# Silu writes into PSUM, and VectorE instead of GpSimd makes the lower halves of the MLP's inner layer and of the normed tokens

## The chip, the cores and the metric

The kernel runs on the 8 cores of one Trainium2 chip. Each core takes 4 of the 32 images and exchanges nothing with the others. The metric is the device time of the slowest core, in microseconds. The change concerns operands, engines and order alone; input, output and the division of the work stay as they are.

## The reference

The input x is 32 images of 96 channels and 56 x 56 pixels. Two blocks follow one another:

```python
x = x + _L0_conv_ref(_gn(x), ...)    # a depthwise circular convolution over the rows, 56 taps
x = x + _L1_conv_ref(_gn(x), ...)    # linear attention in parallel with an MLP, then a projection
# _L1_conv_ref, with xs = the tokens (pixels) x 96 channels
xn = (xs - mu) / jnp.sqrt(var + EPS) * ln_g + ln_b
mid = jax.nn.silu(xn @ fc1_w + fc1_b) @ fc2_w + fc2_b
q, k, v = (xs @ qkv_w), split into 8 heads of 12;  q and k divided by their norms
attn = jnp.einsum('bhld,bhle->bhde', k, v)
o = 0.5 * v + 1.0 / math.pi * jnp.einsum('bhld,bhde->bhle', q, attn)
o = o / jnp.linalg.norm(o, axis=-1, keepdims=True) + mid
out = o @ proj_w + proj_b
```

The MLP widens 96 channels to 384 (the inner layer) and goes back to 96. `_gn` normalises groups of 3 channels over a whole image.

## The kernel before, in words

**Tiles.** A tile is 448 tokens: 4 chunks of 112. An image has 7 tiles, a core 28. The second block runs in a loop over slots s = 0 to 27 (`for s in range(NT)` in each engine's program), software-pipelined by constant lags: slot s normalises tile s (`to_tokens`, `token_stats`, `token_scale`, `to_channels`, `xn_out`), makes q, k, v and the first MLP product of tile s-1 (`qkv`, `fc1`, `silu`, `upper_hidden`, `lower_hidden`), the second MLP product of tile s-2 (`fc2`, `mid_add`), and keys and attention sums of tile s-2 (`attend`, `accumulate`). From slot 9 on it also queries the tile 9 slots back (`query`, `mix`, `mix_sums`), and one slot later that tile's output is transposed (`out_to_channels`), copied (`oT_out`), projected (`proj`) and added to x (`finish`). After the loop a tail written out by hand finishes the last tiles. Convolution steps of the first block are placed in numbered gaps of the slots (`fill(k)`): many in slots 0 to 3, two transposes with their additions and statistics in each of slots 6 to 8, one of each in slots 12 to 18, and none in 9 to 11 and 19 to 26 beside the small steps of a group norm.

**Split numbers.** TensorE multiplies in fp32r. To keep precision, operands are split: the upper half is the value rounded to fp32r by a copy on ScalarE (`xn_hi`, `hid_hi`), the lower half is the value minus the upper half (`xn_lo`, `hid_lo`). A product is then three matmuls (`split_product`, L670 to L672): upper weights by lower values, upper by upper, lower by upper.

**The inner layer before.** `fc1(n, m)` puts 128 x 448 numbers into one of the two banks p_hid0 and p_hid1, by turns, for m = 0, 1, 2. ScalarE's `silu` (L1247) reads the bank and writes hid in SBUF; `upper_hidden` (L1254) copies hid to hid_hi; `lower_hidden` (L445) subtracts the two, both in SBUF. m = 0 is VectorE's (after `mid_add`), m = 1 and 2 are GpSimd's, at the end of its slot. The bank is free as soon as silu has read it (`fc1` waits for s_silu).

**The normed tokens before.** ScalarE's `xn_out` reads the bank p_ch twice: to xn in SBUF (L1222, the query needs it) and to xn_hi (L1224). GpSimd's `rest_of_xn` (L1390) makes xn_lo from xn and xn_hi in SBUF. The bank p_ch is also the place of `out_to_channels` (L740), which waits until xn_hi has been read out of it (s_xn_hi).

**Order.** Each engine runs its list strictly in order, and semaphores tie them together. The order on VectorE in a slot is: token_stats with roots 4 and 5 between, roots 6, roots 7, qk_sums 0, token_scale, mid_add, lower_hidden 0, qk_sums 1, mix, mix_sums, roots 0, accumulate, roots 1, roots 2, finish, roots 3. The roots are eight small steps of an inverse square root on 112 x 96 numbers in SBUF (L1016 step 0, L1021 steps 1 and 4, L1023 steps 2 and 5). `to_tokens(s+1)` on TensorE (L656) waits for `accumulate` (L1043), because both use the bank p_tok. `fc2(n, 0)` waits for `finish`, because the projection and fc2 share the bank p_out. The order on GpSimd is: token_rstd (L1381), mix_scale (L451), key_norms (L1409), query_norms, key_scale (L1424), rest_of_xn (L1390), value_scale (L1431), lower_hidden 1 and 2 (L445).

## Time and profile before

| | |
|---|---|
| median of 3 runs | 454.58 us (452.17 to 456.42) |
| the profiled execution | 453.86 us |
| its slowest core (core 3) | span 452.0 us, mean granted TensorE clock 0.902 |
| the eight cores' spans | 442.5 to 452.0 us |
| TensorE (PE) busy | 380.5 us, 84% |
| VectorE (DVE) busy | 368.0 us, 81% |
| ScalarE (ACT) busy | 267.0 us, 59% |
| GpSimd (POOL) busy | 244.8 us, 54% |
| DMA | 13.26 MB, mean 29 GB/s |

The 1.9 us between the profiled time and the span lie before the first and after the last instruction. "Busy" is time inside an instruction; an instruction that has started and is held up by another engine counts as busy. The first block takes the first 90 us or so, the loop over slots lasts from about 93 to 411 us, the tail to 452 us.

### The profile page before, as it was taken

How to read it: one execution, taken by the hardware profiler on the slowest of the kernel's cores; microseconds unless marked ns; L12 is line 12 of the kernel's file. 1: busy time of each engine (PE TensorE's matmuls, PEld its weight loads, DVE VectorE, ACT ScalarE, POOL GpSimd, SP SyncE). 2: the span in 40 equal slices, each digit the busy share in tenths (PEclk: the TensorE clock that was granted, in tenths of full speed). 3: DMA queues.
4: the chain of work that ended last, by engine and by line, in shares of the span. 5: the costliest groups of instructions: out<-in, count | busy, mean ns of one | idle time of the engine just before them, and what ended most of it. 6: DMA issues, size and time to landing. Idle time of an engine off the chain costs nothing.

```text
span 452.0 us, 8603 instructions; the slowest of 8 cores (442.5 to 452.0 us)
## 1 busy us (share of the span) xinstructions
PE 380.5 (84%) x2881; PEld 306.5 (68%) x2881; DVE 368.0 (81%) x917; ACT 267.0 (59%) x607; POOL 244.8 (54%) x330
## 2 busy tenths in 40 slices
PE   5779988889669777887989998999898888888896
PEld 1556777768567666776767776777677676776852
DVE  6475677649998999776889999999889889899576
ACT  1466484248466565654757776777577577765232
POOL 0243120024756756446577776777777767776423
PEclk9566999899898898766989999999899899999699
DMA  8995000000000000000000000200000030000006
GB/s 184 218 179 120 3 4 1 1 1 1 2 1 0 2 1 1 0 0 2 1 0 2 1 1 1 91 18 1 2 0 2 1 106 4 1 3 0 1 1 213
DMA packets 3335, 13.26 MB, mean 29 GB/s; under 512 B 1228, under 2 KB 2316, under 8 KB 2604
## 3 DMA queue, kind: packets, MB, share of 16 engines
q1 hardware_dynamic: 3292, 12.72, 11.6%
q8 instruction: 23, 0.38, 0.4%
q14 instruction: 20, 0.16, 0.1%
HBM read 7.91 MB, written 4.82 MB: 28 GB/s over the span
## 4 chain that ended last, share of the span: by engine, by line
PE 47%; DVE 18%; issue 17%; ACT 9%; POOL 5%; DMA 2%; SPq 1%; POOLq 0%; ACTq 0%; DVEq 0%
PE p_out L670 5%; PE p_out L671 4%; PE p_out L672 4%; DVE y L1016 4%; PE p_ch L551 3%; DVE x L949 3%; PE p_tok L656 3%; PE p_qkv L670 3%; PE p_qkv L671 3%; PE p_qkv L672 3%; DVE gn_st_mid L908 2%; PE p_hid L672 2%; PE p_hid L670 2%; PE p_hid L671 2%; PE p_hid L624 2%
## 5 line engine op out<-in xcount | busy, mean ns | idle before, releaser
L1240 ACT ACTIVATE first<-p_qkv 112x192 f32<-112x192 f32 x112 | 36.6, 327 | 67.4 <-PE p_qkv L672 65.5
L1381 POOL TENSOR_TENSOR ln_r<-ln_ve,pool_k 112x4 f32<-112x4 f32 x28 | 28.2, 1008 | 73.1 <-DVE ln_ve L979 73.1
L445 POOL TENSOR_TENSOR hid_lo<-hid,hid_hi 128x448 fp32r<-128x448 f32 x55 | 63.1, 1165 | 0.6 <-ACT hid_hi L1254 0.5
L1254 ACT CAST hid_hi<-hid 128x448 fp32r<-128x448 f32 x84 | 48.1, 574 | 25.3 <-PE p_out L672 24.5
L1247 ACT ACTIVATE hid<-p_hid,b 128x448 f32<-128x448 f32 x84 | 53.4, 636 | 10.8 <-PE p_hid L672 8.4
L670 PE MATMUL p_out<-hid_lo,w_2p_hi 128*96 128x448 f32 x84 | 37.4, 445 | 14.4 <-issue 14.4
L1390 POOL TENSOR_TENSOR xn_lo<-xn,xn_hi 96x448 fp32r<-96x448 f32 x28 | 32.2, 1150 | 28.3 <-ACT xn_hi L1224 28.3
L656 PE MATMUL p_tok<-const,xs 96*112 96x96 f32 x112 | 15.8, 269 | 30.3 <-DVE a_acc L1043 23.3
L656 PEld LDWEIGHTS p_tok<-const,xs 96*112 96x112 f32 x112 | 10.9, 143 | 43.7 <-issue 43.7
L1016 DVE SCALAR_TENSOR_TENSOR y<-ss,seed 112x96 int32<-112x96 int32 (+1 forms) x31 | 39.4, 1271 | 0.7
L670 PE MATMUL p_qkv<-w_qkv_lo,xn_hi 96*112 96x288 f32 x112 | 38.2, 341 | 0.3 <-POOL xn_lo L1390 0.3
L672 PE MATMUL p_qkv<-w_qkv_hi,xn_lo 96*112 96x288 f32 x112 | 35.7, 319 | 0.0
L671 PE MATMUL p_qkv<-w_qkv_hi,xn_hi 96*112 96x288 f32 x112 | 35.7, 318 | 0.0
L1241 ACT COPY first<-p_qkv 112x192 f32<-112x192 f32 x112 | 35.4, 316 | 0.0
L671 PE MATMUL p_out<-hid_hi,w_2p_hi 128*96 128x448 f32 x84 | 35.0, 416 | 0.0
L670 PE MATMUL p_hid<-xn_lo,w_hi 96*128 96x448 f32 x84 | 34.6, 412 | 0.0
L551 PE MATMUL p_ch<-idle 128*128 128x512 bf16 x89 | 32.1, 471 | 2.9 <-DMA const<-in_consts 1.6
L995 DVE TENSOR_REDUCE ss<-first 112x32 f32<-112x384 f32 x56 | 30.6, 547 | 4.7 <-ACT first L1241 4.5
L672 PE MATMUL p_out<-hid_hi,w_2p_lo 128*96 128x448 f32 x84 | 34.4, 409 | 0.0
L1021 DVE TENSOR_TENSOR y_t<-y 112x96 f32<-112x96 f32 (+1 forms) x62 | 34.0, 549 | 0.2
L451 POOL TENSOR_TENSOR shared<-shared,y 112x384 f32<-112x384 f32 x27 | 23.6, 878 | 16.1 <-DVE y L1031 16.1
L672 PE MATMUL p_hid<-xn_hi,w_lo 96*128 96x448 f32 x84 | 32.0, 381 | 0.0
(171 smaller groups left out, 1095.5 us busy)
## 6 DMA issues: line engine op xcount, KB each, us to landing
x<-in_x SPq DMA_DIRECT2D x3, 1176.0 KB, 20.4
out<-x SPq DMA_DIRECT2D x3, 1176.0 KB, 6.3
shared<-in_circ SPq DMA_DIRECT2D x2, 1176.0 KB
out<-x SPq DMA_DIRECT2D x7, 168.0 KB, 2.9
x<-in_x SPq DMA_DIRECT2D x3, 336.0 KB, 5.9
hid<-in_fc_w SPq DMA_DIRECT2D x2, 144.0 KB, 6.5
const<-in_consts SPq DMA_DIRECT2D x1, 208.0 KB, 6.5
x<-in_x SPq DMA_DIRECT2D x1, 168.0 KB, 7.6
```

The lines of the kernel that those rows point to most:

```text
L445: ops.tensor_tensor(hid_lo[:, m], hid[:, m], hid_hi[:, m].bitcast(F32), ALU.subtract).then_inc(s_hid_lo[m], 1)
L551: pe.matmul(dst[:], idle[:, 0:128], idle[:], start=True, stop=True)
L656: mm = pe.transpose(p_tok[0:TOK, C * k:C * k + C], xs[:, n % 2, TOK * k:TOK * k + TOK], ident[0:C, 0:C])
L670: pe.matmul(dst, l_hi, r_lo, start=first, stop=False)
L671: pe.matmul(dst, l_hi, r_hi, start=False, stop=False)
L672: return pe.matmul(dst, l_lo, r_hi, start=False, stop=last)
L1016: dve.scalar_tensor_tensor(out=yr.bitcast(I32), in0=part.bitcast(I32), scalar=-0.5, in1=seed[:, used], op0=ALU.mult, op1=ALU.add).then_inc ...
L1021: dve.tensor_tensor(y_t[:, used], yr, yr, ALU.mult).then_inc(s_newton, 1)
L1240: nc.scalar.activation(sqr[:, k, :], src[0:TOK, 0:2 * C], ACT.Square, scale=ROOT_SCALE)
L1241: nc.scalar.copy(kv[:, n % 2, k, :], src[0:TOK, C:3 * C]).then_inc(s_kv, 1)
L1247: nc.scalar.activation(hid[:, m], p_hid[(HM * n + m) % 2][:, 0:TILE], ACT.Silu, bias=b_1[:, m:m + 1]).then_inc(s_silu, 1)
L1254: nc.scalar.copy(hid_hi[:, m], hid[:, m]).then_inc(s_hid_hi, 1)
```

## The change

- `silu` writes its result back into the bank that it reads, and no longer into hid. `upper_hidden` reads the bank.
- `lower_hidden` is VectorE's alone and reads the bank and hid_hi. In a slot s: m = 0 where it stood, m = 1 after the second qk_sums (ahead of mix), m = 2 at the very end of the slot. GpSimd's two are gone.
- `rest_of_xn` is VectorE's, right behind mix, and reads the bank p_ch instead of xn. GpSimd's is gone.
- Waits follow: `fc1` waits until the lower half of the bank's previous content has been made (s_hid_lo) instead of for silu; `to_channels` and `out_to_channels` wait for s_xn_lo instead of s_xn_hi; the tail's `proj_bank_free` waits for the three s_hid_lo.
- In the tail the hidden steps of the last two tiles are VectorE's in the same way.

```diff
--- before.py
+++ after.py
@@ -438,11 +438,13 @@
         def part_count(g, p):
             return CONV_PARTS * g + p + 1
 
-        def lower_hidden(eng, ops, n, m):
-
-            if due(n):
-                eng.wait_ge(s_hid_hi, HM * n + m + 1)
-                ops.tensor_tensor(hid_lo[:, m], hid[:, m], hid_hi[:, m].bitcast(F32), ALU.subtract).then_inc(s_hid_lo[m], 1)
+        def hid_bank(n, m):
+
+            return p_hid[(HM * n + m) % 2]
+
+        def hid_bank_before(n, m):
+
+            return divmod(HM * n + m - 2, HM)
 
         def mix_scale(eng, ops, n, scaled_by):
 
@@ -659,7 +661,7 @@
             def to_channels(n):
                 if due(n):
                     pe.wait_ge(s_norm, n + 1)
-                    wait(pe, s_xn_hi, n)
+                    wait(pe, s_xn_lo, n)
                     wait(pe, s_oT_sb, queried_before(n - 1))
                     for k in range(CH):
                         mm = pe.transpose(p_ch[0:C, TOK * k:TOK * k + TOK], xn_t[:, C * k:C * k + C], ident[0:TOK, 0:TOK])
@@ -720,9 +722,10 @@
 
             def fc1(n, m):
                 if due(n):
-                    wait(pe, s_silu, HM * n + m - 1)
+                    n_before, m_before = hid_bank_before(n, m)
+                    wait(pe, s_hid_lo[m_before], n_before + 1)
                     h, r = slice(128 * m, 128 * m + 128), n % SPLIT_RING
-                    split_product(p_hid[(HM * n + m) % 2][:, 0:TILE], w_1_hi[:, h], w_1_lo[:, h],
+                    split_product(hid_bank(n, m)[:, 0:TILE], w_1_hi[:, h], w_1_lo[:, h],
                                   xn_hi[:, r], xn_lo[:, r]).then_inc(s_fc1, 1)
 
             def out_to_channels(n):
@@ -731,7 +734,7 @@
                 else:
                     pe.wait_ge(s_ohat_last, 1)
                 if n < TAIL:
-                    pe.wait_ge(s_xn_hi, done(qa_slot(n) + 2))
+                    pe.wait_ge(s_xn_lo, done(qa_slot(n) + 2))
                 else:
                     pe.wait_ge(s_oT_sb, n - 1)
                     if oT_bank(n) is p_tok:
@@ -767,7 +770,8 @@
                 if proj_bank(n) is p_qkv1 and n == TAIL + len(TAIL_PROJ_BANKS) - 1:
                     pe.wait_ge(s_fin, TAIL)
                 elif n < TAIL + len(TAIL_PROJ_BANKS):
-                    pe.wait_ge(s_silu, HM * NT)
+                    for lowered in s_hid_lo:
+                        pe.wait_ge(lowered, NT)
                 else:
                     pe.wait_ge(*finished(n - len(TAIL_PROJ_BANKS)))
 
@@ -1054,6 +1058,20 @@
                 dve.tensor_tensor(o_sb[:, n % O_RING], query_bank(n)[0:TOK, 0:CH * C], v_q[:, n % VQ_RING, :],
                                   ALU.add).then_inc(s_o, 1)
 
+            def lower_hidden(n, m):
+
+                if due(n):
+                    dve.wait_ge(s_hid_hi, HM * n + m + 1)
+                    dve.tensor_tensor(hid_lo[:, m], hid_bank(n, m)[:, 0:TILE], hid_hi[:, m].bitcast(F32),
+                                      ALU.subtract).then_inc(s_hid_lo[m], 1)
+
+            def rest_of_xn(n):
+
+                if due(n):
+                    dve.wait_ge(s_xn_hi, n + 1)
+                    r = n % SPLIT_RING
+                    dve.tensor_tensor(xn_lo[:, r], p_ch[0:C, 0:TILE], xn_hi[:, r].bitcast(F32), ALU.subtract).then_inc(s_xn_lo, 1)
+
             def mid_add(n):
 
                 if due(n):
@@ -1092,11 +1110,13 @@
                 fill(3)
                 mid_add(s - LAG_FC2)
                 fill(4, 5)
-                lower_hidden(dve, nc.vector, s - LAG_QKV, 0)
+                lower_hidden(s - LAG_QKV, 0)
                 qk_sums(s - LAG_QKV, 1)
+                lower_hidden(s - LAG_QKV, 1)
                 fill(6)
                 for n in queried(s):
                     mix(n)
+                rest_of_xn(s)
                 fill(7, 8)
                 for n in queried(s):
                     mix_sums(n)
@@ -1111,6 +1131,8 @@
                         finish(n)
                 fill(11)
                 roots(s - LAG_QKV, (3,))
+                if s < NT - 1:
+                    lower_hidden(s - LAG_QKV, 2)
 
             def roots_and(r, first, late=()):
 
@@ -1126,6 +1148,7 @@
 
             last, (qa_4, qa_3, qa_2, qa_1) = NT - 1, BEFORE_TAIL
             roots(last - 1, (4,))
+            lower_hidden(last - 1, 2)
             mix(qa_2)
             roots(last - 1, (5,))
             finish(qa_4)
@@ -1137,11 +1160,12 @@
             roots(last, range(N_OPS))
             accumulate(last - 1)
             mid_add(last - 1)
-            lower_hidden(dve, nc.vector, last, 0)
+            lower_hidden(last, 0)
             mix(qa_1)
+            lower_hidden(last, 1)
             accumulate(last)
             mix_sums(qa_1)
-            lower_hidden(dve, nc.vector, last, 2)
+            lower_hidden(last, 2)
 
             batches = [queried(s) for s in range(TAIL_SLOT, SLOTS)]
             for n in batches[0][1:]:
@@ -1243,15 +1267,15 @@
             def silu(n, m):
                 if due(n):
                     act.wait_ge(s_fc1, HM * n + m + 1)
-                    wait(act, s_hid_lo[m], n)
-                    nc.scalar.activation(hid[:, m], p_hid[(HM * n + m) % 2][:, 0:TILE], ACT.Silu, bias=b_1[:, m:m + 1]).then_inc(s_silu, 1)
+                    nc.scalar.activation(hid_bank(n, m)[:, 0:TILE], hid_bank(n, m)[:, 0:TILE], ACT.Silu,
+                                         bias=b_1[:, m:m + 1]).then_inc(s_silu, 1)
 
             def upper_hidden(n, m):
 
                 if due(n):
                     act.wait_ge(s_silu, HM * n + m + 1)
                     wait(act, s_fc2, HM * (n - 1) + m + 1)
-                    nc.scalar.copy(hid_hi[:, m], hid[:, m]).then_inc(s_hid_hi, 1)
+                    nc.scalar.copy(hid_hi[:, m], hid_bank(n, m)[:, 0:TILE]).then_inc(s_hid_hi, 1)
 
             def mix_squares(n):
                 act.wait_ge(s_o, n + 1)
@@ -1383,13 +1407,6 @@
                     pool.wait_ge(s_rstd, n + 1)
                     nc.gpsimd.tensor_tensor(ln_sd[:, n % 4], ln_ve[:], ln_r[:], ALU.mult).then_inc(s_ln, 1)
 
-            def rest_of_xn(n):
-                if due(n):
-                    pool.wait_ge(s_xn_hi, n + 1)
-                    r = n % SPLIT_RING
-                    nc.gpsimd.tensor_tensor(xn_lo[:, r], xn[:, n % XN_RING], xn_hi[:, r].bitcast(F32),
-                                            ALU.subtract).then_inc(s_xn_lo, 1)
-
             by_head = lambda a: a.rearrange("p k (h d) -> p k h d", d=HD)
             kh = lambda a: a.rearrange("p (k h) -> p k h", k=CH)
             to_heads = lambda a: kh(a).unsqueeze(3).broadcast_to([TOK, CH, HEADS, HD])
@@ -1448,11 +1465,8 @@
                 query_norms(s - LAG_KEY)
                 key_scale(s - LAG_KEY)
                 fill(4, 5, 6, 7)
-                rest_of_xn(s)
                 fill(8, 9, 10, 11)
                 value_scale(s - LAG_KEY)
-                for m in range(1, HM):
-                    lower_hidden(pool, nc.gpsimd, s - LAG_QKV, m)
 
             last, (_, qa_3, qa_2, qa_1) = NT - 1, BEFORE_TAIL
             key_norms(last - 1)
@@ -1461,7 +1475,6 @@
             mix_scale(pool, nc.gpsimd, qa_3, s_ohat)
             key_norms(last)
             key_scale(last)
-            lower_hidden(pool, nc.gpsimd, last, 1)
             value_scale(last - 1)
             mix_scale(pool, nc.gpsimd, qa_2, s_ohat)
             query_norms(last)
```

## Rows read from the trace of the kernel before

**Rows 1.** Waits: engine, line waited for, us in total, times, longest.
```profile
PE p_tok L656 <- DVE a_acc L1043: 23.3, 20, 3.4
```

**Rows 2.** Timeline, slots 4 and 8: start us, us, engine, line; idle before in brackets.
```profile
141.09 0.19 DVE L1016 SCALAR_TENSOR_TENSOR y<-ss,seed 112x96 int32<-112x96 int32 x1
...
190.41 2.32 DVE L1016 SCALAR_TENSOR_TENSOR y<-ss,seed 112x96 int32<-112x96 int32 x1
...
191.46 2.26 POOL L445 TENSOR_TENSOR hid_lo<-hid,hid_hi 128x448 fp32r<-128x448 f32 x2
...
193.04 0.86 PE L656 MATMUL p_tok<-const,xs 96*112 96x96 f32 x4 [3.04 <-DVE a_acc L1043]
```

**Rows 3.** Groups by line, whole run: busy us, mean ns; idle before, releaser.
```profile
L1016 DVE SCALAR_TENSOR_TENSOR y<-ss,seed 112x96 int32<-112x96 int32 (+1 forms) x31 | 39.4, 1271 | 0.7
L1021 DVE TENSOR_TENSOR y_t<-y 112x96 f32<-112x96 f32 (+1 forms) x62 | 34.0, 549 | 0.2
L445 POOL TENSOR_TENSOR hid_lo<-hid,hid_hi 128x448 fp32r<-128x448 f32 x55 | 63.1, 1165 | 0.6 <-ACT hid_hi L1254 0.5
L445 DVE TENSOR_TENSOR hid_lo<-hid,hid_hi 128x448 fp32r<-128x448 f32 x29 | 18.3, 630 | 0.0
L1068 DVE TENSOR_TENSOR x<-p_out,x 96x448 f32<-96x448 f32 x18 | 11.0, 612 | 0.0
```

**Rows 4.** All instructions of L1021: duration ns, min/median/max.
```profile
L1021 DVE TENSOR_TENSOR y_t<-y x62: 225/241/2137, 110.7 to 443.4; 112x96 f32<-112x96 f32 x60, 112x64 f32<-112x64 f32 x2
```

**Rows 5.** Windows of four stretches: length, PE, PEld, DVE, ACT, POOL busy; granted clock.
```profile
101.20:122.14 20.94, 16.94 (x163) 14.64 (x162) 20.30 (x50) 14.53 (x37) 12.00 (x15) 0.97 0.01 2
122.14:208.41 86.27, 66.65 (x366) 58.81 (x366) 74.42 (x187) 48.98 (x121) 49.40 (x71) 0.82 0.00 1
208.41:400.10 191.69, 169.36 (x1069) 138.90 (x1069) 171.67 (x468) 133.92 (x330) 139.93 (x189) 0.96 0.04 14
...
233.44:311.54 78.10, 69.55 (x452) 57.31 (x451) 73.87 (x199) 55.77 (x137) 57.59 (x77) 0.98 0.05 17
```

**Rows 6.** Two of these stretches, instructions of L1016 alone: length, DVE busy, clock.
```profile
101.20:122.14 20.94, 3.61 (x2) 0.97 0.01 2
122.14:208.41 86.27, 14.89 (x7) 0.82 0.00 1
```

**Rows 7.** Timeline, slot 25, which has no convolution step.
```profile
378.97 0.42 PE L670 MATMUL p_out<-hid_lo,w_2p_hi 128*96 128x448 f32 x1 [0.90 <-issue]
...
383.76 0.85 POOL L1424 TENSOR_TENSOR k_hat<-first,s_k 112x384 f32<-112x384 f32 x1
...
383.77 0.56 DVE L1054 TENSOR_TENSOR shared<-p_out,shared 112x384 f32<-112x384 f32 x1
...
383.87 0.59 ACT L1254 CAST hid_hi<-hid 128x448 fp32r<-128x448 f32 x1
...
384.22 0.55 PE L740 MATMUL p_ch<-const,shared 112*96 112x112 f32 x4
...
386.97 0.52 PE L656 MATMUL p_tok<-const,xs 96*112 96x96 f32 x4 [0.59 <-DVE a_acc L1043]
...
389.55 0.41 PE L670 MATMUL p_out<-hid_lo,w_2p_hi 128*96 128x448 f32 x1 [0.64 <-issue]
```

**Rows 8.** Timeline, TensorE behind two of its shorter idle times.
```profile
231.66 0.51 PE L656 MATMUL p_tok<-const,xs 96*112 96x96 f32 x4 [1.95 <-DVE a_acc L1043]
...
278.96 0.41 PE L670 MATMUL p_out<-hid_lo,w_2p_hi 128*96 128x448 f32 x1 [1.95 <-issue]
```

**Rows 9.** Windows behind idle times of TensorE; columns as in Rows 5.
```profile
193.00:199.50 6.50, 6.46 (x23) 5.74 (x24) 5.26 (x20) 2.29 (x7) 3.14 (x7) 0.51 0.00 0
...
233.00:236.50 3.50, 3.50 (x14) 2.84 (x14) 3.32 (x17) 1.79 (x5) 1.49 (x3) 0.57 0.00 0
...
279.00:283.00 4.00, 3.97 (x24) 3.40 (x24) 3.82 (x18) 2.70 (x7) 2.48 (x4) 1.00 0.00 0
```

**Rows 10.** Timeline, VectorE in the tail.
```profile
409.53 1.08 DVE L1021 TENSOR_TENSOR y_t<-y 112x96 f32<-112x96 f32 x1
```


## The prediction

> **What bounds the kernel now.** I read the waits first: TensorE's largest wait in the loop is `to_tokens` for VectorE's `accumulate`, 23.3 us in 20 waits [rows 1]. The timeline shows why VectorE is late there. `roots` 0 takes 0.19 us when nothing holds it (slot 4), but 2.32 us in slot 8, where GpSimd's `value_scale` and then the first of its two `hid_lo` run beside it; behind it stand `accumulate` and TensorE, idle for 3.04 us [rows 2]. In the groups the same thing has a size: L1016 means 1271 ns, L1021 549 [rows 3], where an undisturbed one of this size takes 241, the median of L1021 [rows 4]. Both are VectorE instructions whose two operands lie in SBUF. `mix`, with one operand in PSUM, starts 0.01 us behind a GpSimd instruction and takes its usual 0.56 us [rows 7]. The Trainium skill, SBUF — State Buffer, section "Who interferes with whom", states this as a lock: a VectorE instruction with two SBUF inputs and a GpSimd one that reads SBUF exclude each other for a whole instruction, one that takes an input from PSUM does not take part. By that rule, the trace agrees.
>
> The windows then tell three stretches apart [rows 5]. Slots 1 and 2 are VectorE's: 20.30 of 20.94 us busy. Slots 3 to 9 last 86.27 us, VectorE busy 74.42, TensorE at a granted clock of 0.82. Slots 10 to 26 last 191.69 us, VectorE busy 171.67, clock 0.96. Of that "busy", a part is the waiting above. So the bound is VectorE's list with its held-up instructions, and in the middle stretch also TensorE's half rate, which follows the 3 us idle times: 0.51 over 6.5 us right behind the one of slot 8 [rows 2, 9].
>
> **What the change takes from VectorE.** From the groups [rows 3]: 31 x (1.271 - 0.24) = 32.0 us of L1016, 62 x (0.549 - 0.24) = 19.2 of L1021; together 51.2 us, and some smaller groups of the same kind beside them. GpSimd loses 55 instructions of 1165 ns (63.1 us) and 28 somewhat narrower ones. What stays on it in a slot ends with `value_scale`, right behind `key_scale`, some 2 us before `roots` 0 starts. So I take all of it as gone; the other bound is that the rest of GpSimd's list still meets a root step now and then, for which I leave 5 us.
>
> **What it adds to VectorE.** 55 `hid_lo` and 28 `xn_lo`. The nearest row is an add of a PSUM and an SBUF operand over 448 columns, 612 ns; the SBUF form of `hid_lo` on VectorE is 630 [rows 3]. 83 x 0.612 = 50.8 us, and the 28 that were there stay at 0.6. In numbers of one slot: three more, 1.83 us, for 51.2/28 = 1.8 us of waiting less. The exchange on VectorE's own account is even, and what decides is where the instructions stand. The Trainium skill, VectorE: DVE Perf Modes, in its section on the TRN2 errata, speaks against the change: it gives a fixed part of 120 cycles from PSUM and 58 from SBUF, which as an estimate is 0.065 us for each of 111 subtractions, 7 us more than SBUF operands would cost. Here the trace differs, 612 against 630 ns, and the measurement decides.
>
> **ScalarE.** 84 `silu` write into PSUM; no row shows ScalarE writing there. The nearest is the SBUF form, 84 of which are in the kernel; I bound it at 0.1 us to either side of that and take no difference. Its list between the first `fc2` and `upper_hidden` 1 is full, so 0.1 us on each would be 0.1 to 0.2 us a slot, up to 5 us in all to either side.
>
> **The new chain in a slot with a query and no convolution step** (10, 11, 19 to 26). In slot 25 `fc2` 0 starts at 378.97 and `upper_hidden` 1 ends at 384.46, 5.5 us later, behind a full list of ScalarE [rows 7]. `lower_hidden` 1 must wait for it on VectorE, and behind it are queued `mix`, then `rest_of_xn`: 0.61 + 0.56 + 0.61 us, with their overlaps 1.65, so xn_lo is there at 7.1. `out_to_channels` waits for it now; from its start to the end of `proj` are 2.15 us (384.22 to 386.97 - 0.59), then from `to_tokens` to the end of the second `qkv` 1.95 (389.55 - 0.64 - 386.97). That gives 7.1 + 2.15 + 1.9 = 11.15 us a slot. Slot 25 took 389.55 - 378.97 = 10.58; the ten slots took 191.69 - 78.10 = 113.6 [rows 5]. So 111.5 against 113.6: -2.1. But TensorE, whose idle time was split in two (0.59 and 0.64 us [rows 7]), now has it in one piece of 1.9 us before `out_to_channels`. Idle times of 1.95 us were followed once by a stretch at a clock of 0.57 over 3.5 us, at 233, and once by full rate, at 279 [rows 8, 9]. Such a stretch loses 3.5 x 0.43 = 1.5 us, and it falls on `to_tokens` to `fc2`, which is on the chain. Half of ten, at 1.3 because the chain passes through ScalarE in between: 5 x 1.3 = +6.5. Together +4.4 for the ten.
>
> **Slots 12 to 18** have 1.9 us more of VectorE's work, so ScalarE is done in time and VectorE itself is the chain: -1.8 + 1.83 and a few tenths of waiting, against 78.10 us before [rows 5]. I take 0, bounds -2 and +3.
>
> **Slots 3 to 9** [rows 5, 6]. VectorE's 74.42 us lose 14.89 - 7 x 0.24 = 13.2 of L1016 and some 3.6 of its other held-up steps (seven slots' share of L1021's 19.2 would be 4.8, but here L1016 takes more than its share), and get 21 x 0.61 = 12.8: 70.4. The idle time was 11.85 us, much of it `mid_add` waiting for `fc2` at half rate. Now `accumulate` comes about 0.3 us earlier where the convolution's steps fill the slot, and 2 us earlier in slots 4 and 9, where they don't; TensorE's idle time before it falls from 3 us to about 1.7, with another of 1 us before `fc1` 2, which now waits for `lower_hidden` 0. With less time at half rate I keep 7.6 us of idle time: 78.0 against 86.27, -8.3; bounds -12 (warm throughout) and -3 (as often at half rate).
>
> **Slots 0 to 2.** VectorE's list is full: 3.61 - 0.48 = 3.1 us of waiting goes [rows 6], 7 x 0.61 = 4.3 comes: +1.2.
>
> **The tail.** VectorE is held up there and in the last slot seven times like the 1.08 us of L1021 at 409.53 [rows 10], by 4.2 us in all; two `hid_lo` and one `xn_lo` come in, 1.8 us. -2, bounds -4 and 0.
>
> **Nothing**: `fc1` waiting for `lower_hidden` instead of `silu` in slots from 10 on (m = 0 and 1 need the banks made free in the slot before, m = 2 comes after `query`, later than `lower_hidden` 0); `to_channels` waiting for xn_lo (a whole slot old); no DMA changes and no queue is passed. The cover is gone if VectorE falls a slot's half behind TensorE.
>
> **Sum**: +1.2 - 8.3 + 0 + 4.4 - 2.0 = -4.7 on the profiled execution's 453.86 (span 452.0 and 1.9 around it): 449.2. The median is 0.7 above that execution, so 449.9.
>
> **Rivals.**
> A, the clock stays up: the idle time of 1.9 us is not followed by half rate. For it: 279 [rows 9]. Then +6.5 is not paid: 443.4, and 440 with slots 3 to 9 at their better bound.
> B, the swap is even: waiting that goes was hidden where TensorE's half rate or ScalarE's list sets the slot, and the added 1.83 us fill what was freed. For it: 51.2 against 50.8 us. The loop then keeps its length, 454.
> C, slower: VectorE's `rest_of_xn`, queued behind `lower_hidden` 1, becomes the wait of `out_to_channels`, and every one of the ten slots has a half-rate stretch behind it. +15 instead of +6.5, and slots 3 to 9 gain only 3: 453.9 + 1.2 - 3 - 2.1 + 15 - 2 = 463, or 463.7 against the median. It decides from eight such slots on. Against it: the one of 279.
> D, the change doesn't do what it says: L1016 stays above 1 us because `value_scale` moves into its place. Then its 32 us are not won back: 449.9 + 32 = 482. Against it: `value_scale` follows `key_scale` at once when `rest_of_xn` is gone.
>
> **Chances and range.** Forecast 0.42, A 0.22, B 0.20, C 0.12, D 0.04. The range is 440 to 461: down to A, up to between B and C, ScalarE's unknown inside it. A difference of 1%, 4.5 us, is about what can be told from no change here. Faster by over 1%: A, and a little over half of the forecast case, whose centre is at that edge: 0.47. Same: most of B and the rest of the forecast, 0.33. Slower: C, D and the end of B, 0.20.
>
> **What would show it.** L1016 and L1021 near 240 ns; `hid_lo` near 610 ns on VectorE, 84 of them, and 28 `xn_lo`; `silu` within 0.1 us of what it takes now. Waits of `out_to_channels` (L740) for `xn_lo`, one in each slot from 10 on, of about 1.9 us where there is no convolution step. `p_tok` no longer TensorE's first wait, a clock above 0.82 in slots 3 to 9. Wrong would be: a PSUM operand that costs VectorE more than 0.65 us, a `silu` 0.1 us longer, or a new wait that I have not named between ScalarE and VectorE.

## The result, and the profile after

The changed kernel takes 475.28 us, median of four runs (473.06 to 476.58), where the kernel before took 453.38 in the same comparison. The ratio is 1.0464, with a 95% interval of 1.0369 to 1.0559: slower by 4.6%. The profiled execution took 475.78 us; its slowest core, core 4, has a span of 474.0. So the forecast of 449.9 was wrong in its direction, and the range ended at 461.

The groups of the profile after say first what did happen as worked out (line, engine, operation, operands, count | busy us, mean ns | idle before, and its releaser):

```profile
L1020 DVE SCALAR_TENSOR_TENSOR y<-ss,seed 112x96 int32<-112x96 int32 (+1 forms) x31 | 9.5, 308 | 0.7
...
L1025 DVE TENSOR_TENSOR y_t<-y 112x96 f32<-112x96 f32 (+1 forms) x62 | 16.0, 258 | 0.2
...
L1065 DVE TENSOR_TENSOR hid_lo<-p_hid,hid_hi 128x448 fp32r<-128x448 f32 x84 | 51.7, 616 | 18.0 <-ACT hid_hi L1278 18.0
...
L1073 DVE TENSOR_TENSOR xn_lo<-p_ch,xn_hi 96x448 fp32r<-96x448 f32 x28 | 17.1, 610 | 0.7 <-ACT xn_hi L1248 0.7
...
L1270 ACT ACTIVATE p_hid<-p_hid,b 128x448 f32<-128x448 f32 x84 | 51.1, 609 | 17.7 <-PE p_hid L674 15.3
...
L1278 ACT CAST hid_hi<-p_hid 128x448 fp32r<-128x448 f32 x84 | 45.3, 540 | 12.0 <-PE p_out L674 11.0
```

The root steps that GpSimd held up are short: 308 and 258 ns, where they had 1271 and 549 [rows 3]. The subtractions from PSUM cost VectorE 616 and 610 ns, as the 612 of the forecast. Silu, now from PSUM to PSUM, takes 609 ns. Behind `hid_lo` stand 18.0 us of idle time of VectorE that wait for ScalarE's `upper_hidden` (L1278).

The waits (engine, line waited for, us in total, times, longest):

```profile
PE p_ch L743 <- DVE xn_lo L1073: 29.9, 18, 2.0
...
DVE hid_lo L1065 <- ACT hid_hi L1278: 18.0, 26, 1.0
...
PE p_tok L658 <- DVE a_acc L1047: 9.1, 5, 2.1
```

The wait of `to_tokens` for `a_acc` has fallen from 23.3 us in 20 waits [rows 1] to 9.1 in 5. A larger one has come: `out_to_channels` waits for the new `xn_lo`, 29.9 us in 18 waits.

The windows, cut at the same places as [rows 5], the starts of `token_stats` of slots 0, 3, 10 and 27, with slots 12 to 18 as the last row (length, PE, PEld, DVE, ACT and POOL busy, granted clock, DMA share, GB/s):

```profile
93.24:122.88 29.64, 24.14 (x253) 20.65 (x255) 25.50 (x69) 17.70 (x43) 5.92 (x11) 0.94 0.01 2
122.88:204.14 81.26, 65.29 (x368) 57.04 (x368) 68.13 (x208) 48.22 (x120) 24.92 (x50) 0.85 0.00 1
204.14:421.51 217.37, 187.67 (x1062) 153.75 (x1061) 166.52 (x521) 133.39 (x325) 73.46 (x138) 0.85 0.04 12
232.59:318.42 85.83, 75.22 (x459) 61.55 (x458) 73.86 (x220) 56.17 (x138) 29.78 (x56) 0.92 0.05 15
```

Slots 3 to 9 got shorter, from 86.27 to 81.26 us. Slots 10 to 26 got longer, from 191.69 to 217.37, and there the granted clock fell from 0.96 to 0.85. VectorE is busy 166.52 of 217 us: it does not bound this stretch. The 25.7 us there are more than the 22 that the kernel loses, and the timeline of slot 21, which has no convolution step, shows how it arises (start, us, engine, line; in brackets the idle time before and its releaser):

```profile
351.07 0.55 ACT L1248 CAST xn_hi<-p_ch 96x448 fp32r<-96x448 f32 x1
...
351.49 0.56 ACT L1278 CAST hid_hi<-p_hid 128x448 fp32r<-128x448 f32 x1
352.08 0.62 DVE L1065 TENSOR_TENSOR hid_lo<-p_hid,hid_hi 128x448 fp32r<-128x448 f32 x1 [0.73 <-ACT hid_hi L1278]
352.62 0.55 DVE L1058 TENSOR_TENSOR shared<-p_out,shared 112x384 f32<-112x384 f32 x1
353.09 0.61 DVE L1073 TENSOR_TENSOR xn_lo<-p_ch,xn_hi 96x448 fp32r<-96x448 f32 x1
...
353.84 0.56 PE L743 MATMUL p_ch<-const,shared 112*96 112x112 f32 x4 [1.98 <-DVE xn_lo L1073]
...
355.06 1.78 PE L766 MATMUL p_out<-oT,w_p 96*96 96x448 f32 x2
...
356.63 0.85 PE L658 MATMUL p_tok<-const,xs 96*112 96x96 f32 x4
```

VectorE stands idle for 0.73 us in front of `lower_hidden` 1, which waits for `upper_hidden` 1; `xn_hi` was ready at 351.62, before that wait even ended, but `rest_of_xn` is third in the queue. TensorE idles 1.98 us in one piece. What follows runs at half rate: `proj` (L766) takes 1.78 us, and `to_tokens` 0.85, where at full rate it took 0.52 [rows 7]. Two windows, one inside such a stretch and one outside:

```profile
341.20:347.80 6.60, 6.60 (x21) 4.99 (x20) 4.62 (x21) 2.91 (x8) 2.40 (x5) 0.50 0.00 0
...
374.00:380.00 6.00, 4.71 (x32) 3.91 (x30) 4.38 (x9) 4.38 (x12) 4.10 (x8) 1.00 0.01 3
```

A clock of 0.50 is the 1.2 GHz level, 1.00 the 2.4 GHz one. From the starts of `token_stats`, nine of the slots from 10 on took 10.9 to 12.1 us on core 4, and eight, in which more of the time is at the lower level (10, 11, 13, 14, 20, 21, 22, 25), 13.9 to 14.6. How many there are differs between cores, and the kernel's time is that of its slowest core:

```profile
core 3: 456.3 us, clock 0.895
core 4: 474.0 us, clock 0.856
...
core 6: 456.6 us, clock 0.895
```

Counted over 13.5 us, cores 3 and 6 have four such slots each, cores 0 and 4 have eight; slots 10 to 26 last 207.7 us on core 3 and 217.4 on core 4. Before, all eight cores had one and lay between 190.1 and 191.7.

### The profile page after: what moved, and what is told of

It is laid out like the page before. It is cut to its first block, busy times and chain, and to the rows that moved or that the text cites. A ratio compares the mean times of both kernels' runs of the same rounds, so it can differ in the third digit from the quotient of the medians.

```text
span 474.0 us, 8511 instructions; the slowest of 8 cores (456.3 to 474.0 us)
## 1 busy us (share of the span) xinstructions
PE 400.2 (84%) x2868; PEld 323.4 (68%) x2881; DVE 356.4 (75%) x1000; ACT 267.7 (56%) x607; POOL 139.0 (29%) x247
## 4 chain that ended last, share of the span: by engine, by line
PE 48%; DVE 20%; ACT 12%; issue 11%; POOL 3%; DMA 3%; SPq 1%; POOLq 0%; ACTq 0%; DVEq 0%
PE p_out L766 4%; PE p_out L672 4%; PE p_out L673 4%; PE p_out L674 3%; DVE xn_lo L1073 3%; PE p_hid L626 3%; PE p_ch L553 3%; PE p_qkv L672 3%; DVE gn_st_mid L912 3%; DMA x<-in_x 3%; PE p_tok L658 3%; DVE x L953 3%; PE p_qkv L673 3%; PE p_tok L692 3%; PE p_qkv L674 3%
## 5 line engine op out<-in xcount | busy, mean ns | idle before, releaser
L1065 DVE TENSOR_TENSOR hid_lo<-p_hid,hid_hi 128x448 fp32r<-128x448 f32 x84 | 51.7, 616 | 18.0 <-ACT hid_hi L1278 18.0
L1270 ACT ACTIVATE p_hid<-p_hid,b 128x448 f32<-128x448 f32 x84 | 51.1, 609 | 17.7 <-PE p_hid L674 15.3
L1278 ACT CAST hid_hi<-p_hid 128x448 fp32r<-128x448 f32 x84 | 45.3, 540 | 12.0 <-PE p_out L674 11.0
L672 PE MATMUL p_qkv<-w_qkv_lo,xn_hi 96*112 96x288 f32 x112 | 42.1, 376 | 0.0
L743 PE MATMUL p_ch<-const,shared 112*96 112x112 f32 x96 | 13.5, 263 | 30.1 <-DVE xn_lo L1073 29.9
L743 PEld LDWEIGHTS p_ch<-const,shared 112*96 112x96 f32 x96 | 9.0, 126 | 38.0 <-issue 36.6
L1080 DVE SCALAR_TENSOR_TENSOR x<-p_out,b,x 96x448 f32<-96x448 f32 x28 | 18.9, 676 | 20.5 <-PE p_out L674 20.2
L673 PE MATMUL p_hid<-xn_hi,w_hi 96*128 96x448 f32 x84 | 33.3, 397 | 0.0
L658 PEld LDWEIGHTS p_tok<-const,xs 96*112 96x112 f32 x112 | 15.3, 172 | 25.5 <-issue 25.1
L553 PE MATMUL p_ch<-idle 128*128 128x512 bf16 x79 | 29.7, 488 | 2.2 <-DVE idle L870 1.2
L658 PE MATMUL p_tok<-const,xs 96*112 96x96 f32 x112 | 19.0, 308 | 11.4 <-DVE a_acc L1047 9.1
```

The source lines that it names most:

```text
L553: pe.matmul(dst[:], idle[:, 0:128], idle[:], start=True, stop=True)
L658: mm = pe.transpose(p_tok[0:TOK, C * k:C * k + C], xs[:, n % 2, TOK * k:TOK * k + TOK], ident[0:C, 0:C])
L672: pe.matmul(dst, l_hi, r_lo, start=first, stop=False)
L673: pe.matmul(dst, l_hi, r_hi, start=False, stop=False)
L1065: dve.tensor_tensor(hid_lo[:, m], hid_bank(n, m)[:, 0:TILE], hid_hi[:, m].bitcast(F32), ALU.subtract).then_inc(s_hid_lo[m], 1)
L1270: nc.scalar.activation(hid_bank(n, m)[:, 0:TILE], hid_bank(n, m)[:, 0:TILE], ACT.Silu, bias=b_1[:, m:m + 1]).then_inc(s_silu, 1)
```

## The experiments

Two theories. **W**: the late `xn_lo` makes the loss, as a wait on the way and through the half rate that follows it. **L**: it is VectorE's load, three subtractions more in every slot. All runs are compared with the kernel before on the same chip (452.2 to 454.9 us).

**VectorE's order.** The changed kernel, with `rest_of_xn` ahead of `mix` and of `lower_hidden` 1:

```diff
                 qk_sums(s - LAG_QKV, 1)
+                rest_of_xn(s)
                 fill(6)
                 for n in queried(s): mix(n)
-                ...
-                rest_of_xn(s)
+                lower_hidden(s - LAG_QKV, 1)
```

> The changed kernel with one reordering on VectorE: behind the second qk_sums come rest_of_xn, mix, lower_hidden 1, instead of lower_hidden 1, mix, rest_of_xn. Theory W (place and clock: xn_lo comes late because it is queued behind lower_hidden 1, which waits for upper_hidden 1; TensorE idles 1.0 to 2.0 us before out_to_channels and then runs at half rate, and that is the loss): the wait of out_to_channels, 29.9 us in 18 waits, falls under 6, the loop's mean clock rises above 0.93, and the time comes to 443 to 452 us. Theory L (load: VectorE's list with 83 more instructions is simply too long, whatever their order): 466 to 475 us, as not one instruction is saved.

Measured: 421.13 us, ratio 0.9272 (0.9218 to 0.9326). The same instructions in another order are 54 us faster than the changed kernel and 33 faster than the kernel before. That is W's direction, and well beyond what W expected. The timeline of this kernel on core 7 shows the same place in a slot without a convolution step, then its waits and the window of slots 10 to 26:

```profile
349.42 0.56 ACT L1278 CAST hid_hi<-p_hid 128x448 fp32r<-128x448 f32 x1
349.58 0.62 DVE L1073 TENSOR_TENSOR xn_lo<-p_ch,xn_hi 96x448 fp32r<-96x448 f32 x1 [0.30 <-ACT xn_hi L1248]
350.12 0.54 DVE L1058 TENSOR_TENSOR shared<-p_out,shared 112x384 f32<-112x384 f32 x1
350.35 0.56 PE L743 MATMUL p_ch<-const,shared 112*96 112x112 f32 x4 [0.56 <-DVE xn_lo L1073]
350.59 0.61 DVE L1065 TENSOR_TENSOR hid_lo<-p_hid,hid_hi 128x448 fp32r<-128x448 f32 x1
```

```profile
PE p_tok L658 <- DVE a_acc L1047: 11.1, 13, 1.6
...
PE p_ch L743 <- DVE xn_lo L1073: 4.9, 10, 0.6
```

```profile
197.93:373.38 175.45, 162.77 (x1064) 132.71 (x1064) 164.17 (x521) 131.65 (x327) 73.46 (x138) 1.00 0.05 15
```

`xn_lo` and `mix` now fill the time in which VectorE waited for `upper_hidden` 1. TensorE's wait is 0.56 us, not 1.98; the clock stays at 1.00; slots 20 to 26, which have no convolution step, take 9.6 to 9.9 us.

**The clock alone.** The changed kernel with matmuls of no use in TensorE's idle time, so that the wait stays and the half rate goes:

```diff
                 fc1(s - LAG_QKV, 2)
+                if queried(s - 1):
+                    keep_clock(p_tok, 4 if 12 <= s <= 18 else 7)
                 for n in queried(s - 1):
                     out_to_channels(n)
```

> The changed kernel, with nothing moved, but TensorE fills its idle time before out_to_channels with dummy matmuls of 128 x 512 in bfloat16 into the bank p_tok, 7 in a slot without convolution steps and 4 in slots 12 to 18. The wait for xn_lo stays, only its consequence for the clock is taken away. If half rate is the price of the wait: slots of 11.1 to 11.5 us throughout instead of 14 us at half rate, 447 to 457 us. If the wait itself (its 30 us on the chain) is the price: 468 to 478 us.

Measured: 444.28 us, ratio 0.9765 (0.9725 to 0.9804), a little below what was expected if half rate is the price. Its window of slots 10 to 26, and the place in slot 21, where the matmuls without use (L553) end shortly before `out_to_channels`:

```profile
203.93:395.46 191.53, 182.33 (x1145) 142.40 (x1162) 165.31 (x520) 133.50 (x327) 73.47 (x138) 0.99 0.05 14
```

```profile
346.08 1.46 PE L553 MATMUL p_tok<-idle 128*128 128x512 bf16 x6
...
347.98 0.56 PE L743 MATMUL p_ch<-const,shared 112*96 112x112 f32 x4 [0.45 <-DVE xn_lo L1075]
```

This splits the loss. Of the 54 us between the changed kernel and the reordered one, 475.3 - 444.3 = 31 go with the half rate, and 444.3 - 421.1 = 23 are left once the clock is kept up. In the stretch of slots 10 to 26: 217.37 with wait and half rate, 191.53 with the wait alone, 175.45 with neither. So 25.8 of the 31 lie there, and 5 more in the tail, which has the same wait once more: 52.5 us in the changed kernel, 47.2 here. Of the 23, the wait accounts for the 16.1 of this stretch and not for all: between the two slowest cores, slots 3 to 9, where there is no `out_to_channels`, differ by 3.4 us (81.2 and 77.8), and the time ahead of slot 0 by 3.1. The 191.53 are the same on all cores within 0.2 us, and as long as the 191.69 before [rows 5]. The split is that of the medians; the runs of the changed kernel are from another comparison than the two others.

**One part each.** The kernel before, with `xn_lo` alone moved to VectorE (from PSUM, behind `mix`), and the changed kernel with `xn_lo` left on GpSimd (`out_to_channels` then waits for `xn_hi` only, as before):

```diff
-                rest_of_xn(s)                 # GpSimd
+                rest_of_xn(s)                 # VectorE, behind mix; PE waits for s_xn_lo
```

> The kernel of before with one half of the change: xn_lo alone is made by VectorE from PSUM behind mix, and to_channels and out_to_channels wait for it; the inner layer is as before (hid in SBUF, two of three lower halves on GpSimd). Theory W: without lower_hidden 1 ahead of it xn_lo is ready some 0.7 us after TensorE wants it instead of 1.6 to 2.0, too short an idle time to bring half rate often: 450 to 460 us, L1016's counterpart still held up by GpSimd's hid_lo. Theory L: half of nothing, 454 to 458. If the wait for xn_lo alone is the culprit: 465 us and more.

```diff
-                rest_of_xn(s)                 # VectorE
+                rest_of_xn(s)                 # GpSimd; PE waits for s_xn_hi
```

> The other half of the change alone: silu writes into PSUM and VectorE makes all three lower halves of the inner layer; xn_lo stays on GpSimd, made from SBUF, and to_channels and out_to_channels wait for xn_hi as before. Theory W: no wait of out_to_channels on VectorE, clock as before or better, the waiting behind GpSimd's hid_lo gone: 440 to 452 us. A third theory P (fc1 now waits until VectorE has read the bank, and mix is queued behind lower_hidden 1): 462 us and more, with the waits at fc1 and at mix. Theory L: 460 to 468.

Measured: 421.71 us, 0.9267 (0.9220 to 0.9315), and 427.11 us, 0.9395 (0.9341 to 0.9448). Each part by itself makes the kernel faster by 6 to 7%, more than any of the theories had expected; only both together in that order are slower. In the first, nothing stands between `mix` and `rest_of_xn` and no `lower_hidden` 1 stands ahead: TensorE waits 0.6 us. In the second, the wait doesn't exist. So neither PSUM operands, nor silu in PSUM, nor the load of 55 `hid_lo` costs this kernel time on balance. Two groups of the first:

```profile
L1016 DVE SCALAR_TENSOR_TENSOR y<-ss,seed 112x96 int32<-112x96 int32 (+1 forms) x31 | 19.5, 630 | 0.7
...
L445 POOL TENSOR_TENSOR hid_lo<-hid,hid_hi 128x448 fp32r<-128x448 f32 x55 | 62.6, 1141 | 34.1 <-ACT hid_hi L1262 34.1
```

`roots` 0 has over a third of its waiting left, 630 ns against 1271 [rows 3], since GpSimd still makes its 55 `hid_lo`; yet the kernel gains as much as with both parts in the good order. That with `xn_lo` gone those come earlier and so beside less harmful work is my reading of it, not shown.

**Which instruction stands in the way.** The changed kernel with only `lower_hidden` 1 moved, behind `mix` and `rest_of_xn`:

> The changed kernel with one instruction of a slot moved: lower_hidden 1 stands behind rest_of_xn, so VectorE's order is mix, rest_of_xn, lower_hidden 1. If what made xn_lo late is lower_hidden 1 with its wait for upper_hidden 1: xn_lo comes 1.0 to 1.4 us earlier, waits of 0.6 us at most, 419 to 425 us, as far as the order rest_of_xn, mix, lower_hidden 1 went (421). If having mix ahead of it is as harmful: 435 us or more.

Measured: 423.72 us, 0.9340 (0.9257 to 0.9423), as expected. So `lower_hidden` 1 ahead of `rest_of_xn` makes nearly the whole difference. For `mix` ahead of it 2.6 us are left, which the intervals of the two ratios do not tell from nothing.

**The wait without VectorE's part in it.** The kernel before, where `to_channels` and `out_to_channels` wait for the `xn_lo` that GpSimd makes:

```diff
-    pe.wait_ge(s_xn_hi, done(qa_slot(n) + 2))
+    pe.wait_ge(s_xn_lo, done(qa_slot(n) + 2))
```

> The kernel of before with nothing moved, only the two waits of the change: to_channels and out_to_channels wait for xn_lo, which GpSimd still makes. In the trace of before xn_lo was ready 1.5 us after out_to_channels wanted to start, so this puts the changed kernel's wait into the old kernel without any other part of the change. Theory W (late xn_lo, TensorE idle, half rate): waits of about 1.5 us in each slot from 10 on, slots of 12 to 14 us, 465 to 485 us. Theory L (load of VectorE, which is untouched here): 453 to 458 us.

Measured: 460.99 us, 1.0166 (1.0090 to 1.0242), under what W expected and above L's. The wait alone, nothing else changed, makes the kernel slower: `p_ch` waits 21.1 us in 18 waits, and slots 10 to 26 take 195 to 198 us. The loss is smaller than in the changed kernel: the longest wait is 1.8 us, not 2.0, the total 21.1, not 29.9, and on each core three or four slots from slot 10 on take 13.1 to 14.0 us, where the changed kernel has four to eight of over 13.5.

**What the lock is worth.** The kernel before with GpSimd's `hid_lo` narrowed to 56 of 448 columns, and nothing given to VectorE instead:

```diff
-    ops.tensor_tensor(hid_lo[:, m], hid[:, m], ...)
+    w = slice(0, TILE if ops is nc.vector else 56)
+    ops.tensor_tensor(hid_lo[:, m, w], hid[:, m, w], ...)
```

> The kernel of before, in which GpSimd makes only 56 of the 448 columns of its two lower halves in each tile (the rest stays zero, so a part of the lower halves of the inner layer is left out), and VectorE gets nothing more to do. It shows what VectorE's waiting behind GpSimd's long instructions is worth. If it is worth what it measures (51 us of held-up instructions, most of them on the chain, and TensorE's half rate behind them): 410 to 430 us. If it was hidden behind other work (my rival B): 445 to 455 us.

Measured: 398.13 us, 0.8783 (0.8717 to 0.8850), 12 us below the range that was expected. Shorter `hid_lo` on GpSimd alone give 56.7 us against the kernel before. The window of slots 10 to 26, and the group of `roots` 0:

```profile
189.11:351.76 162.65, 159.73 (x1064) 132.70 (x1063) 143.75 (x468) 132.11 (x325) 113.47 (x189) 1.00 0.05 16
...
L1018 DVE SCALAR_TENSOR_TENSOR y<-ss,seed 112x96 int32<-112x96 int32 (+1 forms) x31 | 18.7, 603 | 0.7
```

TensorE is busy 159.73 of 162.65 us, so there is little idle time left in this stretch. Rival B, that the waiting was hidden anyway, falls. `roots` 0 is still held up for part of the time, 603 ns, as the rest of GpSimd's list stays; and GpSimd's list as a whole is shorter (busy 113.47 us, 139.93 before [rows 5]), which this run does not separate from the lock. Of the 29 us between this and the 191.69 before, the order of the first experiment wins 16; the other 13 stand beside VectorE's added subtractions (busy 164.17 of 175.45 us there, 143.75 here).

**The price of load, and of place.** The reordered kernel with a reduction of no use, 0.54 us, added in each slot: ahead of `rest_of_xn`, and behind `lower_hidden` 1.

```diff
                 qk_sums(s - LAG_QKV, 1)
+                spare_work(s)          # first kernel
                 rest_of_xn(s)
                 ...
                 lower_hidden(s - LAG_QKV, 1)
+                spare_work(s)          # second kernel
```

> The kernel of e1 (xn_lo and mix ahead of lower_hidden 1, 421.1 us) with one more VectorE instruction in each slot, a reduction of 96x384 like qk_sums (0.54 us, of no use to anyone), put between qk_sums 1 and rest_of_xn, so that it lies on the way to out_to_channels. Theory L (VectorE's load: in e1 it is busy 82.2 of 86 us in the stretch 204 to 290 and 78.8 of 85 in 290 to 375, so it is the bound there): about 17 slots by 0.54 us less the 0.2 us of slack that each has, 4 to 9 us more, 425 to 431. Theory W (what counts is how late xn_lo comes): TensorE's idle time ahead of out_to_channels grows by 0.54 us in every slot and gives the half rate back in some, 431 to 445.

> The same reduction of 0.54 us in each slot of e1's kernel, but behind lower_hidden 1, off the way to out_to_channels. Theory L: the same 425 to 431 as with the reduction ahead of rest_of_xn. Theory W: little, 421 to 425, well under the other run.

Measured: 428.62 us, 0.9476 (0.9451 to 0.9500), and 437.27 us, 0.9660 (0.9636 to 0.9684). The first is where L put it, 7.5 us above the reordered kernel. The second is where neither theory put it: 16.1 above, about twice the price for the same work in the place that I took for the harmless one. The two ran on another chip than the reordered kernel; by the ratios it is 9 and 18. L has the number of the first right, but not its place: slots 10 to 26 take 177.6 to 177.8 us there on the eight cores, where the reordered kernel takes 175.4 to 177.0, and slots 3 to 9 take 78.8 to 80.3, where it takes 70.6 to 77.8. In the second kernel they take 181.3 to 184.4 and 80.9 to 83.9. The waits of the second kernel:

```profile
PE p_tok L659 <- DVE a_acc L1048: 17.4, 13, 2.1
PE p_ch L744 <- DVE xn_lo L1074: 5.1, 10, 0.6
```

Behind `lower_hidden` 1 stand `mix_sums`, `roots` 0 and `accumulate`, and `to_tokens` waits for them: 11.1 us of that wait became 17.4. Ahead of `rest_of_xn` there is some of VectorE's idle time (0.30 us in the timeline above) to take the reduction up: its wait for `xn_hi` there fell from 5.8 us in all to 0.3 in the first kernel, and was 6.1 in the second. Once `xn_lo` is in time, this is the tighter way.

**Two attempts to go on.** The kernel before with `xn_lo` alone, but ahead of `mix`; and the reordered kernel with `accumulate` earlier, ahead of the convolution step and of `roots` 0.

> The kernel before with xn_lo alone on VectorE, as in e3 (421.7 us), but ahead of mix. Theory W: the 0.6 us by which out_to_channels waited for xn_lo in 18 slots of e3 falls away, while mix is 0.6 us later: 412 to 420. Rival, that after e3's order the slot is held by something else (VectorE's load, the divisors behind mix): 420 to 424.

Measured: 427.38 us, 0.9444 (0.9418 to 0.9471): worse than behind `mix` (421.71) and outside both expectations. Slots 10 to 26 take 177.7 to 180.8 us on its cores, 174.1 behind `mix`. In that kernel GpSimd's `hid_lo` run beside VectorE and a shift of 0.6 us changes what they hold up; I have not separated which instruction it is.

```diff
                 lower_hidden(s - LAG_QKV, 1)
+                if not queried(s): accumulate(s - LAG_A)
                 fill(7, 8)
+                if queried(s) and s <= 18: accumulate(s - LAG_A)
                 for n in queried(s): mix_sums(n)
+                if queried(s) and s > 18: accumulate(s - LAG_A)
                 roots(s - LAG_QKV, (0,))
-                accumulate(s - LAG_A)
```

> The kernel of e1 (421.1 us) with accumulate earlier in VectorE's order: in slots without a query right behind lower_hidden 1, in slots 12 to 18 behind the conv step and ahead of mix_sums, in the others behind mix_sums and ahead of roots 0. In e1 to_tokens waits 1.3 to 1.6 us for a_acc in seven of the early slots (L658 <- L1047: 11.1 us in 13 waits), because a conv step of 1.04 us and roots 0 stand ahead of accumulate, while attend has ended by then. If that wait is what sets those slots, some 1.2 us go in each, and half-rate time with them: 408 to 416. If VectorE's load sets them (it is busy 96.8 of 111 us there), the order changes nothing: 419 to 423.

Measured: 422.31 us, 0.9304 (0.9245 to 0.9364), the same as without it. Its waits:

```profile
PE p_ch L667 <- DVE xn_t L990: 7.8, 12, 1.3
PE p_hid L672 <- DVE hid_lo L1065: 7.3, 7, 1.5
...
PE p_tok L658 <- DVE a_acc L1047: 2.2, 5, 0.4
```

The wait for `a_acc` has nearly gone, and `to_channels` and `fc1` wait for VectorE in its place. That is what a full list looks like: an order only moves the wait along it.

> The same order of accumulate in the kernel before, with nothing else changed (the wait of to_tokens for a_acc is 23.3 us in 20 waits there). If the wait is a matter of the order alone, it goes here too and the kernel gains as much as in e11 or more: 435 to 445. If the stalls of VectorE behind GpSimd's long instructions hold it, most stays: 448 to 455.

Measured: 448.98 us, 0.9882 (0.9846 to 0.9918), inside the case in which the stalls stay. Some 5 us were a matter of order; for the rest the runs above, in which GpSimd's long instructions became fewer or shorter, are the ones that gained.

The version to keep is the reordered one, 421.1 us. That with `xn_lo` alone, 421.7, is its equal.

## Why the prediction was wrong

The prediction's sum was -4.7 us against the profiled span of 452.0; the measured change is 474.0 - 452.0 = +22.0. By its own steps, on core 4 after and core 3 before, from the starts of `token_stats`:

| Part | Predicted | Measured |
|---|---|---|
| Slots 0 to 2 | +1.2 | 29.64 - 28.99 = +0.7 |
| Slots 3 to 9 | -8.3 (-12 to -3) | 81.26 - 86.27 = -5.0 |
| Slots 12 to 18 | 0 (-2 to +3) | 85.83 - 78.10 = +7.7 |
| Ten slots with a query and no convolution step | +4.4 | 131.54 - 113.59 = +18.0 |
| Tail, from slot 27 on | -2.0 (-4 to 0) | 52.49 - 51.90 = +0.6 |

Two rows of it mix two cores that differed before the change too. Slots 3 to 9 took 86.3 us on core 3 before, the shortest of the eight, and 92.0 on core 4; the tail took 51.9 us on core 3, with a clock of 0.50 from 425 to 430 us, and 47.4 at most on the seven others. Core 4 against itself took 10.7 us less in slots 3 to 9 (92.0 and 81.3) and 5.1 more in the tail (47.4 and 52.5).

**Instructions: right.** L1016 and L1021 lost 29.9 and 18.0 us where 32.0 and 19.2 were taken; a subtraction from PSUM costs 610 to 616 ns; silu is within 0.1 us; the lock went with the long instructions. The 7 us more of the Trainium skill, VectorE: DVE Perf Modes, section on the TRN2 errata, did not come: 616 ns from PSUM, 630 from SBUF [rows 3].

**The chain in the ten slots: right at full rate.** It was worked out at 11.15 us a slot, 111.5 for ten. With the clock kept up by matmuls of no use, the ten took 24.16 + 87.62 = 111.8; slot 10, which still begins at half rate there behind the wait for `a_acc`, took 13.0 of it and the others 11.0 on average. That the sum agrees within 0.3 us is in part luck: the nine others took 1.6 us less than 9 x 11.15, and slot 10 took 1.9 more. The wait of 1.9 us before `out_to_channels`, behind `lower_hidden` 1 and `mix`, was named with its place and its size, and measured 1.98.

**The failing step: what the half rate costs, and how often it comes.** The prediction took five stretches at 1.3 us, +6.5. Measured are 131.54 - 111.8 = 19.8 in the ten slots alone: on core 4 six of them (10, 11, 20, 21, 22, 25), at 2.7 to 3.4 us above 11.15, and some tenths in the others. The price was read from a window of 3.5 us at 0.57 [rows 9]; but another row of that same group, behind the idle time of 3.04 us, had 6.5 us at 0.51, and the stretches here are of this kind (0.50 over 6.60 us in the window above, half of which is lost). I took the short one because the idle time of 1.95 us was nearest in size. The count was read from two such idle times, one with half rate behind it and one without. The trace before has a third, which I had not taken in:

```profile
321.12 0.52 PE L656 MATMUL p_tok<-const,xs 96*112 96x96 f32 x4 [1.96 <-DVE a_acc L1043]
...
322.50:326.00 3.50, 3.50 (x14) 2.90 (x13) 3.30 (x17) 1.85 (x5) 1.53 (x3) 0.55 0.00 0
```

So two of three were followed by half rate, and not one of two. The relief "because the chain passes through ScalarE" wasn't there either: six of the slots lost nearly the whole. And the count was a mean over outcomes, while the time is that of the slowest of eight cores: on core 3 four slots fell, on cores 0 and 4 eight.

**Slots 12 to 18: the wait was left out.** I reasoned that ScalarE is done in time there and the swap is even. The swap is: with the clock kept up they take 307.84 - 228.09 = 79.75 us, +1.65, inside the bounds. But `out_to_channels` waits there too (1.59 us before L743 in slots 12 to 14), and slots 13 and 14 fell to half rate, at 14.1 us each: the other 6.1 us. The tail holds the same wait: 1.98 us at 431.89, with a clock of 0.53 from 434.50 to 440.50. The prediction counted no half rate there either, and put the tail at -2.0; on core 4 it is +5.1. With the clock kept up it takes 47.2 us, where it took 47.4 before: these 5 us are half rate too.

**Slots 3 to 9: right in sign, and somewhat too small.** The -5.0 of the table is core 4 after against core 3 before. Each core against itself gained 7.8 to 14.5 us, where -8.3 was forecast: core 3 gained 10.5, core 4 10.7.

**The rivals.** C was the right mechanism, with the right instruction, wait and kind of loss, at a chance of 0.12. It was sized at +15 us with 1.5 for each slot; with 3 for each it would have given 478.7, 3.4 above the result. That this is so near is luck in part: it takes 30 us from ten slots, where six of them, slots 13 and 14 and the tail lost 31 between them. What put C so low was one idle time of 1.95 us with full rate behind it (279, [rows 8]). One case in two, and really in three, did not carry that much. B is half right: the loop from slot 10 on does keep its length at full rate (191.53 and 191.69), yet not because the removed waiting was hidden. It was worth 16 us there once `xn_lo` was in time. The prediction saw the 1.9 us of wait and put it on the path, but it compared with the slot before and found -2, and did not ask what the slot would be without the wait: 9.6 to 9.9 us in slots 20 to 26 of the reordered kernel, not 11.15.

## What to carry to other kernels

When a step is moved onto an in-order engine, ask what stands ahead of it in that queue and what that waits for: here a 0.61 us subtraction queued behind one that waits for a slower engine turned a gain of 33 us into a loss of 22, and a change of two lines in the order turned it back. Take half the length of the longest half-rate stretch that the profile shows behind an idle time (here 3.3 us) as what each idle time that grows in one piece may cost. Go through every stretch of the kernel for such places, the tail too, and count them on the slowest core, not on the average one. For a difference by stages, compare each core with itself. A sum that comes out near zero because a new wait cancels a removed one is a finding about the new wait: work out the slot without it before anything else.

## What the runs showed of the hardware

ScalarE was faster on PSUM than on SBUF in both of the steps that moved. Before:

```profile
L1247 ACT ACTIVATE hid<-p_hid,b 128x448 f32<-128x448 f32 x84 | 53.4, 636 | 10.8 <-PE p_hid L672 8.4
...
L1254 ACT CAST hid_hi<-hid 128x448 fp32r<-128x448 f32 x84 | 48.1, 574 | 25.3 <-PE p_out L672 24.5
```

Silu took 636 ns with its output in SBUF and 609 with it in PSUM; `upper_hidden`, whose input moved from SBUF to PSUM, 574 and 540. Over 84 of each this frees 5.1 us of ScalarE. The Trainium skill, Perfetto Trace Analysis, section "Optimizing Scalar/DVE Operations", gives ScalarE a fixed part of some 93 ns on SBUF and 51 on PSUM; the 27 and 34 ns here have that direction and are somewhat less than its 42. For VectorE the same section has PSUM as the dearer, by about 65 ns. The trace differs: 616 ns from PSUM, 630 from SBUF [rows 3], and 614 from SBUF where GpSimd's `hid_lo` were narrowed, so that less waiting stands in it.

Half-rate stretches behind equal idle times differ in length, and sometimes there is none. On core 4, 1.98 us ahead of 353.84 were followed by half rate until past 361.50; behind 1.98 us ahead of 367.85, matmuls were back at 0.36 to 0.37 us from 372.07 on. On core 6, 1.99 us ahead of 341.81 were followed by full rate:

```profile
341.80:350.50 8.70, 8.69 (x60) 7.55 (x60) 7.23 (x26) 6.77 (x18) 3.59 (x8) 1.00 0.01 2
```

Cores that run the same program got four to eight long slots from it. Which idle time gets a stretch, and how long a one, can't be told from its length in these traces, and stays open.
